# The first batch of an attention block taken in halves of its tokens, other first loads, and a changed layout for the row maxima

## The chip, the cores and the metric

One core of one Trainium2 chip runs the whole program. The metric is the device time of one execution in microseconds (us). TensorE (PE in the rows) multiplies matrices into PSUM, VectorE (DVE), ScalarE (ACT) and GpSimd (POOL) work on tiles, and SyncE (SP) issues all DMA transfers, one after the other, in the order in which they are written. Semaphores order the engines; there is no scheduler. Each engine runs its own list of instructions.

## The reference, cut to what matters

For each of 8 batches of 1024 tokens with 256 features:

```
h = layernorm(x) * (1 + ca) + sa                    # ca, sa, ga ... = silu(c) @ wmod, one row a batch
q, k, v = h @ Wq.T + bq, h @ Wk.T + bk, h @ Wv.T + bv        # 16 heads of 16
s = q @ k.T / 4 ;  p = softmax of s inside each 128x128 block, causal mask, masked blocks 0
o = softmax(p over all 1024 keys) @ v                # a second softmax over the first one's result
x = x + ga * (o @ Wo.T + bo)
h = layernorm(x) * (1 + cb) + sb
x = x + gb * spikes(relu(h @ Wfc.T)**2 @ Wproj.T)    # five steps of a spiking neuron, mean count
```

The first softmax needs the row maximum of every block; the second needs none, but its sums and a division.

## The kernel before, in words

The attention of one batch is four groups of four heads (a batch is a period of 36 steps, a group 9 steps, 288 steps in all). A step n is one unit of scores, 512 columns for each of four heads, and every engine has a function `step(n)`. In a step TensorE does: the products with v of the unit seven steps back (line 822), the column sums of the unit before (812), the spread of one over the sums (851), the scores of four heads (797, 800), three or four tiles of row maxima for the *next* group (`maxima`, 772, 775), and **pieces**: a transpose of normalised tokens (T1, line 682), a projection to q or k for 512 tokens (QK 0 to 7, line 706), a projection to v (V 0 to 3, line 691), the suffix sums of v (BH, BT), and for batches further back the output projection and the feed-forward. Tables (`FRONT`, `BACK`, `FIRST`, ...) name the step and the place in it of each piece; `FIRST` is that of the first period. Pieces and scores share two PSUM banks in turn, so a piece is emptied by ScalarE before the bank is used again, two items later.

A group's maxima: VectorE reduces 18 tiles of 128x1024 (line 1183) into `negmax`, splits it into a high and a low bf16 part (`split_maxima`, a CAST at line 1197 and a TENSOR_TENSOR at line 1199, both into `maxp`), TensorE turns `maxp` (line 785, called a turn here), ScalarE copies it to `m_sb` (1057), and four DMAs put it as extra rows under q. The scores of the next group wait for these rows. 33 turns happen: two for the first group, one for each of the 31 others.

```
negmax = sb("negmax", [P, QH, SLOTS])               # 4 heads, 42 slots
maxp = sb("maxp", [P, SLOTS, 2, QH], BF16)
hi, lo = (maxp[:, own, a, :].rearrange("p w h -> p h w") for a in range(2))
dve.tensor_copy(hi, negmax[:, :, own])
dve.tensor_tensor(lo, negmax[:, :, own], hi, ALU.subtract)
```

In front of step 0 stands a **front** for batch 0. SP loads x (1 MB), c, constants, wmod (1.5 MB), a one-hot table and the weights. VectorE takes the statistics of eight token tiles and normalises them; TensorE makes shift and scale columns from wmod (`columns_of(0)`, line 868), four transposes, QK 0 to 3 (both halves of the tokens for the first two groups' q and k), a bias product (882), the gate rows (887), `columns_of(1)`, QK 4 to 7. VectorE splits QK 0 to 3 in three bf16 parts each, SP stores them to DRAM and loads them back as stacks of 96 rows (`q_st`, `k_st`, 1024 columns for each head). Five tiles of maxima, a turn, five more tiles and V 0 and V 1 follow; eight more tiles stand in steps 0 and 1, and their turn at the end of step 1. The gate arithmetic stands on VectorE between the splits and the first tile. GpSimd copies the one-hot rows under k eight times and splits QK 4 to 7.

Of the kernel before, what the change touches and what calls it, by code (L numbers as in the profile page):

```python
# [8 lines left out]
ALU = mybir.AluOpType  # L9
# [4 lines left out]
P = 128  # L14
# [49 lines left out]
for _h in range(QH):  # L64
# [11 lines left out]
SECOND_AT = {2: 3, 3: 3, 4: 3, 5: 3, 6: 3, 7: 3}  # L76
# [5 lines left out]
FRONT = {(2, 1): ('T1', 0), (1, 0): ('T1', 1), (1, 1): ('T1', 2), (5, 0): ('T1', 3), (3, 1): ('QK', 0), (5, 1): ('QK', 1), (6, 0): ('QK', 2), (13, 0): ('QK', 3), (15, 0): ('QK', 4), (16, 1): ('QK', 5), (17, 0): ('QK', 6), (15, 1): ('V', 0), (19, 1): ('QK', 7), (24, 0): ('V', 1), (21, 1): ('V', 2), (29, 0): ('V', 3), (35, 0): ('BH', 0), (35, 1): ('BT', 0)}  # L82
BACK = {(8, 0): ('AT', 0), (8, 1): ('AT', 1), (9, 0): ('AT', 2), (12, 0): ('AT', 3), (10, 0): ('O', 0), (11, 0): ('O', 1), (12, 1): ('O', 2), (14, 0): ('O', 3), (18, 0): ('T2', 0), (18, 1): ('T2', 1), (20, 1): ('T2', 2), (24, 1): ('T2', 3), (19, 0): ('F1', 0), (20, 0): ('F1', 1), (21, 0): ('F1', 2), (23, 0): ('F1', 3), (26, 1): ('F1', 4), (27, 0): ('F1', 5), (27, 1): ('F1', 6), (28, 0): ('F1', 7), (32, 0): ('F1', 8), (32, 1): ('F1', 9), (33, 0): ('F1', 10), (34, 1): ('F1', 11), (38, 0): ('F1', 12), (39, 0): ('F1', 13), (40, 0): ('F1', 14), (40, 1): ('F1', 15)}
# [6 lines left out]
NEAR = {(39, 0): ("F1", 12), (39, 1): ("F1", 13), (41, 0): ("F1", 14), (41, 1): ("F1", 15)}  # L90
NEAR_QUANTA = {36: (0, 0, 0, 1), 37: (1, 1, 0, 1), 38: (2, 0, 3, 0), 42: (2, 2, 2, 2), 43: (2, 2, 2, 2)}
LATE = {(2, 0): ("AT", 0), (2, 1): ("AT", 1), (4, 0): ("O", 0), (4, 1): ("O", 1), (8, 0): ("AT", 2), (8, 1): ("AT", 3),
        (9, 0): ("T2", 0), (9, 1): ("T2", 1), (10, 0): ("O", 2), (10, 1): ("O", 3), (11, 0): ("F1", 0), (11, 1): ("F1", 1),
        (12, 0): ("F1", 2), (12, 1): ("F1", 3), (13, 0): ("F1", 4), (13, 1): ("F1", 5)}
# [80 lines left out]
PROLOGUE = [("T1", 0, n) for n in range(4)] + [("QK", 0, n) for n in range(8)] + [("V", 0, n) for n in range(2)]  # L175
# [71 lines left out]

def turns(n):
# [33 lines left out]
def score_slots():  # L282

    out, held, at = {}, [None, None], 0
    steps = [[*PROLOGUE[:12], ("turn", 0, 0), *PROLOGUE[12:]]]
    for n in range(LAST):
# [4 lines left out]
        steps.append([*begin, st[1], st[2], st[3], p[1], turn] if late_turn(n) else [*begin, st[1], turn, st[2], st[3], p[1]])  # L291
# [77 lines left out]
def build(nc, x, wqT, wkT, wvT, woT, bq, bk, bv, bo, wfcT, wprojT, cT, wmod, consts, out):  # L369
# [4 lines left out]
    with ExitStack() as ctx:  # L374
# [31 lines left out]
        negmax = sb("negmax", [P, QH, SLOTS])  # L406
# [28 lines left out]
        gate_sb, gate_t, gate_u = (ef[0:B, 2560 + 2 * D * n:2560 + 2 * D * (n + 1)] for n in range(3))  # L435
# [101 lines left out]
        def _(sp):  # L537
# [18 lines left out]
            def load_stacks(g):  # L556
# [3 lines left out]
                for par in range(2):  # L560
# [1033 lines left out]
```

## Time and profile before

| what | value |
|---|---|
| median of 3 runs, lowest, highest | 2343.7, 2340.61, 2345.05 us |
| the profiled execution: time, span | 2340.14, 2338.3 us |
| busy share of the span: PE, DVE, ACT, POOL | 93%, 75%, 66%, 49% |
| mean granted clock of TensorE | 0.992 of full speed |

The profiled execution is 3.6 us under the median of the runs, and 1.84 us of its time lie outside the span.

### The profile page before, as it was taken

The page shows a single profiled execution, that of the slowest core. Times are in us where ns is not written, and L with a number is a line of the kernel's source. Part 1 is how long each engine was busy: PE and PEld are TensorE (multiplying, and loading weights), DVE is VectorE, ACT ScalarE, POOL GpSimd, SP SyncE. Part 2 cuts the span into 40 slices and gives each one's busy share as a digit, 9 for nine tenths or more (in the row PEclk, how much of TensorE's full clock was granted, in tenths as well). Part 3 has the DMA queues.
Part 4 walks back from the last instruction along what each step waited for, and adds up shares of the span by engine and source line. Part 5 has one row for each costly group of instructions (what it writes and reads, how often), then busy time and mean ns, then how long its engine had stood idle before and what let it go on. Part 6 is the DMA issues. An engine that isn't in the chain of part 4 may idle for free.

```text
span 2338.3 us, 47111 instructions
## 1 busy us (share of the span) xinstructions
PE 2184.4 (93%) x19388; PEld 1242.1 (53%) x19388; DVE 1748.5 (75%) x2115; ACT 1541.8 (66%) x2157; POOL 1137.6 (49%) x1070
## 2 busy tenths in 40 slices
PE   6889889999999999999998999999999999989998
PEld 4444344465555555455554655545555565545567
DVE  7887888768787676886778777786877767788466
ACT  2577677766667667676777766776667766667741
POOL 3153133545664456644676257663576544443540
PEclk9999999999999999999999999999999999999999
DMA  5233122211122113121133102231022211101000
GB/s 188 64 116 89 48 62 75 84 48 39 53 64 84 53 35 91 49 61 53 35 91 95 50 18 60 66 109 48 9 70 78 84 31 51 33 21 32 7 28 25
DMA packets 114066, 140.25 MB, mean 60 GB/s; under 512 B 8648, under 2 KB 86760, under 8 KB 113856
## 3 DMA queue, kind: packets, MB, share of 16 engines
q1 hardware_dynamic: 113856, 137.24, 20.7%
q8 instruction: 157, 2.57, 0.5%
q14 instruction: 53, 0.43, 0.1%
HBM read 74.28 MB, written 58.74 MB: 57 GB/s over the span
## 4 chain that ended last, share of the span: by engine, by line
PE 79%; DVE 12%; ACT 5%; issue 2%; DMA 1%; SPq 0%; ACTq 0%
PE pv L822 11%; PE sums L812 9%; PE score L797 9%; PE score L742 9%; PE ring L772 9%; PE sums L754 9%; DVE e L1205 5%; PE score L691 5%; PE score L706 4%; DVE negmax L1183 4%; PE ring L851 4%; PE score L800 2%; PE ring L775 2%; PE score L682 2%; ACT e L1066 2%
## 5 line engine op out<-in xcount | busy, mean ns | idle before, releaser
L1066 ACT ACTIVATE e<-score 128x512 f32<-128x512 f32 x1152 | 672.0, 595 | 374.2 <-PE score L800 202.3
L1205 DVE TENSOR_TENSOR e<-ring,e 128x1024 f32<-128x1024 f32 x576 | 681.3, 1224 | 276.3 <-PE ring L851 275.8
L1183 DVE TENSOR_REDUCE negmax<-ring 128x8 f32<-128x1024 f32 x576 | 681.4, 1220 | 138.2 <-PE ring L775 127.4
L1071 ACT ACTIVATE e<-e 128x2048 f32<-128x2048 f32 x288 | 548.8, 1906 | 4.1 <-DVE e L1205 4.1
L797 PE MATMUL score<-q_st,k_st 112*128 112x512 bf16 (+3 forms) x1536 | 458.8, 330 | 56.8 <-ACT e L1066 21.9
L772 PE MATMUL ring<-k_st,q_st 96*128 96x512 bf16 (+3 forms) x1664 | 387.7, 318 | 46.3 <-DVE e L1205 24.1
L1514 POOL TENSOR_SCALAR r_p<-r_b,ab 128x256 bf16<-128x256 f32 x96 | 89.6, 934 | 539.0 <-DVE r_b L1211 539.0
L822 PE MATMUL pv<-e,v 128*17 128x512 f32 (+3 forms) x3072 | 312.7, 494 | 1.3 <-DVE o_t L1223 1.3
L812 PE MATMUL sums<-e,d_ones 128*32 128x256 f32 x4608 | 304.6, 383 | 1.3
L797 PEld LDWEIGHTS score<-q_st,k_st 112*128 112x128 bf16 x1536 | 147.6, 97 | 246.5 <-issue 119.5
L1493 POOL TENSOR_TENSOR gT<-gT 128x512 f32<-128x512 f32 x112 | 117.2, 1050 | 326.0 <-ACT gT L1039 326.0
L754 PE MATMUL sums<-w_proj,gT 128*128 128x256 f32 x896 | 257.6, 394 | 4.4 <-DVE r_b L1209 3.5
L742 PE MATMUL score<-hT,w_fc 128*128 128x256 f32 x1024 | 244.6, 384 | 2.7 <-ACT e L1066 1.4
L812 PEld LDWEIGHTS sums<-e,d_ones 128*32 128x32 f32 x4608 | 148.2, 111 | 178.6 <-issue 97.8
L772 PEld LDWEIGHTS ring<-k_st,q_st 96*128 96x128 bf16 x1664 | 149.0, 99 | 160.7 <-DVE e L1205 53.2
L775 PE MATMUL ring<-mask_q,id_b 128*128 128x128 bf16 x1024 | 222.2, 222 | 0.0
L742 PEld LDWEIGHTS score<-hT,w_fc 128*128 128x128 f32 x1024 | 190.2, 191 | 35.0 <-ACT e L1066 8.5
L800 PE MATMUL score<-id_b,mask_q 128*128 128x128 bf16 x1024 | 192.8, 220 | 0.0
L754 PEld LDWEIGHTS sums<-w_proj,gT 128*128 128x128 f32 x896 | 150.3, 192 | 32.6 <-DVE r_b L1209 6.6
L1505 POOL TENSOR_SCALAR below<-n 128x512 bf16<-128x512 f32 x104 | 154.9, 1490 | 6.8
L1039 ACT ACTIVATE gT<-score 128x512 f32<-128x512 f32 x112 | 66.9, 597 | 125.0 <-PE score L742 125.0
L775 PEld LDWEIGHTS ring<-mask_q,id_b 128*128 128x128 bf16 x1024 | 100.5, 98 | 52.2 <-issue 3.7
(148 smaller groups left out, 2544.4 us busy)
## 6 DMA issues: line engine op xcount, KB each, us to landing
q_st<-q_parts SPq DMA_DIRECT2D x31, 768.0 KB, 6.0
k_st<-k_parts SPq DMA_DIRECT2D x31, 768.0 KB, 8.7
q_parts<-qk_p SPq DMA_DIRECT2D x30, 384.0 KB, 2.6
k_parts<-qk_p SPq DMA_DIRECT2D x28, 384.0 KB, 2.6
x_in<-in_x SPq DMA_DIRECT2D x8, 1024.0 KB, 5.6
q_parts<-qk_p SPq DMA_DIRECT2D x30, 256.0 KB, 2.9
x_res<-in_x SPq DMA_DIRECT2D x30, 256.0 KB, 4.5
k_parts<-qk_p SPq DMA_DIRECT2D x28, 256.0 KB, 2.9
```

The lines of the kernel that those rows point to most:

```text
L742: mm = pe.matmul(ps[:, HALF * i:HALF * i + HALF], w_fc[:, k, P * f:P * f + P], (last_h if r == LB else hT2)[:, k, HALF * c:HALF * c + HALF ...
L754: mm = pe.matmul(sums[:, HALF:HALF + D], gT[:, f, P * i:P * i + P], w_proj[:, f, :], start=(n > NUNIT and f == 0), stop=(f == NF - 1), ski ...
L772: mm = pe.matmul(slot[:, c:stop], q, k_st[0:KROWS, g % 2, hh, c + shift:stop + shift], start=True, stop=not own, skip_group_check=True)
L775: mm = pe.matmul(slot[:, diag:diag + P], id_b[:, :], mask_q[:, :], start=False, stop=True, skip_group_check=True)
L797: mm = pe.matmul(slot[:, c:c + qb - qa], k_st[0:KROWS + MROWS, g % 2, hh, P * j:P * j + P], q_st[0:KROWS + MROWS, g % 2, hh, qa:qb], start ...
L800: mm = pe.matmul(slot[:, c:c + P], mask_q[:, :], id_b[:, :], start=False, stop=True, skip_group_check=True)
L812: mm = pe.matmul(sums[32 * hh:32 * hh + 32, 0:HALF], d_ones[:, 2 * TRI - 1 - row:2 * TRI + 31 - row], e[:, m % ES, hh, HALF * c:HALF * c + ...
L822: mm = pe.matmul(pv[32 * hh:32 * hh + VW, qa - at:qb - at], v1[:, b % 2, j, QH * g + hh, :], e[:, m % ES, hh, c:c + qb - qa], start=start, ...
L1066: act.activation(e[:, n % ES, hh, :], score[SCORE_SLOT["st", n, hh][0]][:, :], ACT.Exp, scale=DK ** -0.5).then_inc(e1_done, 1)
L1071: act.activation(v, v, ACT.Exp).then_inc(e2_done, 1)
L1183: dve.tensor_reduce(negmax[:, hh:hh + heads, at:at + NB // heads], slot[:, :].rearrange("p (h a n) -> p h a n", h=heads, n=P), AX_X, ALU.m ...
L1205: dve.tensor_tensor(v, ring[no % 2][:, :].rearrange("p (i n) -> p i n", i=2), v, ALU.mult).then_inc(ring_free, 1)
```

## The change

- **Front by halves.** x comes as two loads of four token tiles. Norm, transposes and projections go (first half) T1 0, T1 1, QK 0, QK 2, (second half) T1 2, T1 3, QK 1, QK 3. The parts of QK 0 and QK 2 are stored and loaded as stacks of 512 columns, then those of QK 1 and QK 3. The first five tiles of maxima read the first 512 columns alone.
- **Loads.** c has a semaphore of its own; wmod comes as its first third (0.5 MB) and, after the q and k weights and the second half of x, as the rest.
- **One-hot rows.** GpSimd copies once; two DMAs copy the other seven.
- **Places.** Six constant copies go from VectorE to ScalarE; the bias splitting from VectorE to GpSimd; the gate arithmetic from before the first tile to behind the fifth, with SP's store of the gates, the load of batch 1 and the stores of QK 4 to 7 behind it. The gate rows use another PSUM bank.
- **Pieces.** A step has four places for pieces, one behind each head's scores; places 0 and 1 of the old tables are now 0 and 3. `FIRST` is new: V 2 moves from step 2 to step 1; T1 of batch 1 from steps 10 and 11 to 9, 10 and 12; QK 0 to 7 from steps 12 to 19 (place 0) to 11, 12, 13, 14, 15, 21, 22 and 30 at places 1, 3, 3, 1, 1, 2, 0, 2; V 0 to 3 from steps 20 to 23 to 18, 20, 23, 24; BH and BT from 26 to 35. In group 1 the 18 tiles go 3, 4, 2, 1, 4, 4 to steps 2 to 7 instead of 3 to each.
- **Layout.** `negmax` is slots by heads instead of heads by slots, for every group.

```
-SECOND_AT = {2: 3, 3: 3, 4: 3, 5: 3, 6: 3, 7: 3}
+SECOND_AT = {2: 3, 3: 4, 4: 2, 5: 1, 6: 4, 7: 4}
-for _k in range(8):
-    FIRST[12 + _k, 0] = ("QK", 1, _k)
+    (10, 1): ("T1", 1, 0), (10, 3): ("T1", 1, 1), (11, 1): ("QK", 1, 0), (12, 2): ("T1", 1, 3), (12, 3): ("QK", 1, 1),
...
+PROLOGUE = [("T1", 0, 0), ("T1", 0, 1), ("QK", 0, 0), ("QK", 0, 2), ("T1", 0, 2), ("T1", 0, 3), ("QK", 0, 1), ("QK", 0, 3)]
...
-        negmax = sb("negmax", [P, QH, SLOTS])
+        negmax = sb("negmax", [P, SLOTS, QH])
...
-            load_x(0)
-            sp.dma_start(c_T, cT).then_inc(mod_in, 16)
-            sp.dma_start(wmod_sb, wmod.rearrange("(k p) n -> p k n", p=P)).then_inc(mod_in, 16)
+            sp.dma_start(x_in[:, 0:half, :], x_rows[:, 0, 0:half, :]).then_inc(xin_in, 16)
+            sp.dma_start(c_T, cT).then_inc(c_in, 16)
+            sp.dma_start(wmod_sb[:, :, 0:2 * D], wmod_rows[:, :, 0:2 * D]).then_inc(mod_in[0], 16)
...
+            for n in (0, 2):
+                store_parts(0, n)
+            sp.wait_ge(onehot, 1)
+            one_hot = k_st[own, 0, 0, :].unsqueeze(1)
+            sp.dma_start(k_st[own, 0, 1:QH, :], one_hot.to_broadcast([MROWS, QH - 1, S])).then_inc(onehot_copied, 16)
+            sp.dma_start(k_st[own, 1, :, :], one_hot.to_broadcast([MROWS, QH, S])).then_inc(onehot_copied, 16)
+            first_stacks(0)
+            for n in (1, 3):
+                store_parts(0, n)
+            first_stacks(1)
+            load_maxima(0, range(NB // 2))
             sp.wait_ge(gates_made, 1)
             sp.dma_start(gate_dram, gate_sb).then_inc(gates_stored, 16)
-            for n in (4, 5):
-                store_parts(0, n)
-            load_maxima(0, range(NB // 2))
             load_x(1)
-            for n in (6, 7):
+            for n in (4, 5, 6, 7):
                 store_parts(0, n)
...
-                dve.tensor_reduce(negmax[:, hh:hh + heads, at:at + NB // heads], ...
+                dve.tensor_reduce(negmax[:, at:at + NB // heads, hh:hh + heads].rearrange("p w h -> p h w"), ...
-                hi, lo = (maxp[:, own, a, :].rearrange("p w h -> p h w") for a in range(2))
+                hi, lo = (maxp[:, own, a, :] for a in range(2))
-                dve.tensor_copy(hi, negmax[:, :, own]).then_inc(max_hi, 1)
+                dve.tensor_copy(hi, negmax[:, own, :]).then_inc(max_hi, 1)
-                dve.tensor_tensor(lo, negmax[:, :, own], hi, ALU.subtract).then_inc(max_lo, 1)
+                dve.tensor_tensor(lo, negmax[:, own, :], hi, ALU.subtract).then_inc(max_lo, 1)
```

The order on TensorE in the front, before: the columns (ring<-e), all transposes, then QK 0 to 3, the bias product, the gate rows, the second columns, QK 4 to 7 and the first tile of maxima.

```order
L868 MATMUL ring<-e 128x8 x8
L682 MATMUL score<-id_f,x_in 128x128 x16
L706 MATMUL score<-hT,w_q 128x512 x4
L706 MATMUL score<-hT,w_k 128x512 x4
L882 MATMUL pv<-w_o,e 32x256 x2
L887 MATMUL ring<-e 8x256 x4
L868 MATMUL ring<-e 128x8 x8
L706 MATMUL score<-hT,w_q 128x512 x4
L706 MATMUL score<-hT,w_k 128x512 x4
L772 MATMUL ring<-k_st,q_st 128x128
```

The same stretch of TensorE in the change:

```order
L894 MATMUL ring<-e 128x8 x8
L706 MATMUL score<-id_f,x_in 128x128 x8
L730 MATMUL score<-hT,w_q 128x512 x2
L730 MATMUL score<-hT,w_k 128x512 x2
L706 MATMUL score<-id_f,x_in 128x128 x8
L730 MATMUL score<-hT,w_q 128x512 x2
L730 MATMUL score<-hT,w_k 128x512 x2
L910 MATMUL pv<-w_o,e 32x256 x2
L916 MATMUL sums<-e 8x256 x4
L730 MATMUL score<-hT,w_q 128x512 x4
L894 MATMUL pv<-e 128x8 x8
L730 MATMUL score<-hT,w_k 128x512 x4
```

The first half's q and k now stand ahead of the second half's transposes; all the rest still stands ahead of the first tile.

The order on TensorE at the second turn, from the last tile of step 1 to the first tile of step 2, before (score<-w_v,hT is V 2):

```order
L772 MATMUL ring<-k_st,q_st 128x256 x5
L785 MATMUL score<-id_b,maxp 64x128 x4
L812 MATMUL sums<-e,d_ones 32x256 x8
L691 MATMUL score<-w_v,hT 128x256 x4
L772 MATMUL ring<-k_st,q_st 128x128
```

In the change (the two V pieces are V 2 and V 3):

```order
L798 MATMUL ring<-k_st,q_st 128x256
L715 MATMUL score<-w_v,hT 128x256 x4
L798 MATMUL ring<-k_st,q_st 128x256 x4
L811 MATMUL score<-id_b,maxp 64x128 x4
L838 MATMUL sums<-e,d_ones 32x256 x8
L715 MATMUL score<-w_v,hT 128x256 x4
L798 MATMUL ring<-k_st,q_st 128x128
```

V 2 stands ahead of the last tile of step 1, and V 3, which stood at the end of step 2, takes its place.

The order on VectorE around the split of a later group, before:

```order
L1183 TENSOR_REDUCE negmax<-ring 128x8 x2
L1183 TENSOR_REDUCE negmax<-ring 128x4x2
L1197 CAST maxp<-negmax 128x4x42
L1199 TENSOR_TENSOR maxp<-negmax,maxp 128x4x42
L1157 BN_STATS ln_stats<-x_res 128x6 x2
```

In the change:

```order
L1199 TENSOR_REDUCE negmax<-ring 128x8 x2
L1199 TENSOR_REDUCE negmax<-ring 128x4x2
L1213 CAST maxp<-negmax 128x42x4
L1215 TENSOR_TENSOR maxp<-negmax,maxp 128x42x4
L1173 BN_STATS ln_stats<-x_res 128x6 x2
```

Nothing moves here: the inner dimension of the two instructions is four heads that lie side by side in both tiles, where it was 42 slots that lie side by side in `negmax` and 16 bytes apart in `maxp`. From step 36 on this is the only difference on any engine.

## Rows read from the trace of the kernel before

**Rows 1.** Windows: length, us busy on PE, PEld, DVE, ACT, POOL; clock, DMA share, GB/s.

```profile
12.67:38.80 26.13, 25.99 (x92) 15.19 (x92) 22.70 (x46) 11.96 (x18) 11.51 (x12) 1.00 0.45 145
32.14:36.00 3.86, 3.86 (x10) 1.71 (x9) 3.76 (x10) 1.86 (x4) 0.87 (x1) 1.00 1.01 341
43.00:58.90 15.90, 13.17 (x64) 8.10 (x62) 11.33 (x11) 1.61 (x3) 6.32 (x6) 0.68 0.49 163
83.60:121.50 37.90, 31.17 (x336) 13.25 (x334) 37.01 (x56) 24.11 (x39) 11.38 (x12) 0.95 0.04 9
121.50:188.00 66.50, 59.49 (x534) 27.77 (x534) 49.95 (x51) 50.88 (x72) 30.66 (x30) 0.97 0.43 129
188.00:248.40 60.40, 54.78 (x576) 28.22 (x576) 45.94 (x46) 43.79 (x62) 16.47 (x18) 1.00 0.26 79
248.40:307.00 58.60, 47.20 (x494) 20.42 (x492) 52.93 (x75) 39.85 (x56) 12.90 (x15) 0.97 0.14 34
578.00:858.00 280.00, 268.69 (x2420) 153.56 (x2418) 210.85 (x247) 192.83 (x271) 157.19 (x146) 1.00 0.21 60
```

**Rows 2.** Timeline of the front: start us, duration us, engine, line, instructions [idle before <-releaser].

```profile
11.60 0.22 ACT L1085 ACTIVATE e<-e 128x16 f32<-128x16 f32 x1 [9.61 <-DMA e<-in_wmod]
12.67 3.55 PE L868 MATMUL ring<-e 128*128 128x8 f32 x16 [12.67 <-DVE e L1336]
20.13 3.68 PE L706 MATMUL score<-hT,w_q 128*128 128x512 f32 x8
29.88 1.95 PE L868 MATMUL ring<-e 128*128 128x8 f32 x16
40.04 0.22 PE L772 MATMUL ring<-k_st,q_st 96*128 96x128 bf16 x1 [1.24 <-DMA k_st<-k_parts]
40.35 0.48 DVE L1380 MEMSET pv<- 128x512 f32 x1
```

**Rows 3.** Timeline of steps 0 to 2.

```profile
59.80 0.68 SPq L564 DMA_DIRECT2D q_st<-q_parts  x1
65.55 4.62 DVE L1183 TENSOR_REDUCE negmax<-ring 128x8 f32<-128x1024 f32 x4 [0.77 <-PE ring L775]
73.80 2.46 PE L691 MATMUL score<-w_v,hT 128*128 128x256 f32 x8
76.09 0.22 PE L772 MATMUL ring<-k_st,q_st 96*128 96x128 bf16 x1
81.88 1.22 DVE L1183 TENSOR_REDUCE negmax<-ring 128x8 f32<-128x1024 f32 x1 [1.51 <-PE ring L775]
```

**Rows 4.** DMA issues of 54 to 62 us: KB each, us to landing.

```profile
k_st<-k_parts SPq DMA_DIRECT2D x1, 768.0 KB, 11.2
```

**Rows 5.** Busy us of step 17, columns as in rows 1.

```profile
178.70:188.00 9.30, 7.85 (x62) 2.90 (x61) 5.65 (x7) 7.12 (x12) 3.49 (x3) 1.00 0.68 184
```

**Rows 6.** The split's instructions, whole trace: duration ns min/median/max, forms.

```profile
L1197 DVE CAST maxp<-negmax x33: 308/607/1268, 49.6 to 2156.4; 128x168 bf16<-128x168 f32 x31, 128x64 bf16<-128x64 f32 x1, 128x104 bf16<-128x104 f32 x1
L1199 DVE TENSOR_TENSOR maxp<-negmax,maxp x33: 443/920/1630, 50.0 to 2157.0; 128x168 bf16<-128x168 f32 x31, 128x64 bf16<-128x64 f32 x1, 128x104 bf16<-128x104 f32 x1
```

**Rows 7.** Waits of 300 to 2240 us: total us, times, longest.

```profile
PE score L785 <- DVE maxp L1199: 14.1, 13, 1.5
```

**Rows 8.** Timeline of one split beside GpSimd, 697 to 704 us.

```profile
698.89 1.17 POOL L1480 TENSOR_TENSOR qk_p<-qk_f,qk_p 128x512 bf16<-128x512 f32 x1
700.14 1.21 POOL L1482 TENSOR_TENSOR qk_f<-qk_f,qk_p 128x512 f32<-128x512 f32 x1
699.19 1.27 DVE L1197 CAST maxp<-negmax 128x168 bf16<-128x168 f32 x1
700.49 1.62 DVE L1199 TENSOR_TENSOR maxp<-negmax,maxp 128x168 bf16<-128x168 f32 x1
```

**Rows 9.** Contiguous instructions of the same kinds: busy us, mean ns, idle before.

```profile
L1330 DVE CAST id_b<-e 128x128 bf16<-128x128 f32 x1 | 0.2, 221 | 0.0
L1302 DVE TENSOR_TENSOR e<-e,x_res 128x256 f32<-128x256 f32 x4 | 1.7, 424 | 0.1
```

More of the change, by code:

```diff
@@ L117, in placed @@
 def placed(n):
-    out = [None, None]
+    out = [None] * QH
     b, at = divmod(n, PERIOD)
-    for k in range(2):
+    for k in range(QH):
         if b == 0 and (at, k) in FIRST:
@@ L245, with first_no @@
         RING_NO["o", turned_out(_n)[0], int(turned_out(_n)[1][0] > 0)] = len(RING_NO)
+def first_no(r, half=0):
+    return r + 1 if r else half
 def turns(n):
@@ L284, in score_slots @@
     out, held, at = {}, [None, None], 0
-    steps = [[*PROLOGUE[:12], ("turn", 0, 0), *PROLOGUE[12:]]]
+    steps = [[*PROLOGUE[:13], ("turn", 0, 0), *PROLOGUE[13:]]]
     for n in range(LAST):
@@ L762, in maxima @@
                     pe.wait_ge(first_stack[k], 32)
+                elif g == 0 and k in range(FIRST_TILES, FIRST_TILES + 3 * QH, 3):
+                    pe.wait_ge(first_stack[(k - FIRST_TILES) // 3], 64)
                 elif g and k == 0:
@@ L915, in step @@
                     one_over_sums(n - LAG_R, 1)
-                if piece_first(n) and first:
-                    piece(first)
+                if piece_first(n) and p[0]:
+                    piece(p[0])
                 if mixed(n):
@@ L1095, in _ @@
             take_turned(0, range(NB // 2))
-            for item in PROLOGUE[12:]:
-                take(item)
-            act.wait_ge(gates_stored, 16)
-            act.wait_ge(cols_ready, 2)
+            take(PROLOGUE[13])
             def step(n):
                 b, s = divmod(n, PERIOD)
-                first, second = placed(n)
+                p = placed(n)
                 t = n // TRI - 1
@@ L1356, in _ @@
-            dve.memset(one[:, :], 1.0)
-            dve.memset(b_out[:, :], 0.0)
-            for n in range(4):
+            first_half_norm(0)
+            dve.wait_ge(consts_in, 16)
+            dve.tensor_copy(id_f[:, :], c_sb[:, C_ID:C_ID + P])
+            dve.tensor_copy(id_b[:, :], c_sb[:, C_ID:C_ID + P]).then_inc(ready, 1)
+            lower, upper = slice(0, NB // 2), slice(NB // 2, NB)
+            newton(first_no(0), aggr1, exp1_done, newton1, mv1, ln_b, rstd1, lower)
+            normalise(first_no(0), range(4), x_in, mv1, rstd1, newton1, xn1[0])
@@ L1359, in _ @@
+            take_columns(0)
+            first_half_norm(1)
+            newton(first_no(0, 1), aggr1, exp1_done, newton1, mv1, ln_b, rstd1, upper)
+            normalise(first_no(0, 1), range(4, NB), x_in, mv1, rstd1, newton1, xn1[1])
+            for n in (0, 2, 1, 3):
                 split_first(n)
+            for k in range(FIRST_TILES):
+                maxima(0, k)
             dve.wait_ge(mod_product, 3)
-            dve.tensor_copy(gate_sb, ring[1][0:B, BANK:BANK + 2 * D]).then_inc(mod_own, 1)
+            dve.tensor_copy(gate_sb, sums[0:B, 0:2 * D]).then_inc(mod_own, 1)
@@ L1408, in step @@
                     invert(t)
-                first, second = placed(n)
-                if first and first[0] == "O":
-                    take_output(first)
+                p = placed(n)
+                for item in p[:2]:
+                    if item and item[0] == "O":
+                        take_output(item)
                 tiles = tiles_of(n)
@@ L1414, in step @@
                     maxima(g, k)
-                if second and second[0] == "O":
-                    take_output(second)
+                for item in p[2:]:
+                    if item and item[0] == "O":
+                        take_output(item)
                 if turned_out(n):
```

294 lines of the change are left out of this document (140 added, 154 removed), and 4 rows, old and new, of the table FIRST.

## The prediction, made before the run

> **What bounds the kernel now.** I read the busy time by stretch first, then the timeline of the front and of steps 1 and 2, the DMA issues there, the split of the maxima and what waits for it, and last the price of like instructions on contiguous data. Everything is measured inside the profiled execution of before, 2340.14 us; the median of the runs is 3.6 us above it, the mean of all four executions is 2342.4, 2.3 above it.
>
> The stretches of [rows 1] are: the front's matmuls, the gate arithmetic, the end of the front, then cuts at the first exponential of steps 3, 9, 18, 27 and 36, and one whole period. In the steady period TensorE is busy 268.69 of 280 us: it is the bound, and only its idle 11.31 us (4.0%) can go. In the first period it differs by stretch. Steps 3 to 8 are VectorE's (37.01 of 37.90 busy). Steps 9 to 17 have TensorE idle 7.0 us, 18 to 26 5.6, 27 to 35 11.4. The front is a chain: wmod lands at 11.6, VectorE makes silu(c), TensorE begins at 12.67 [rows 2] and then works without a gap to 38.8 (25.99 of 26.13 us [rows 1]); it waits 1.24 us for the stacks, and the first tile starts at 40.04 [rows 2]. The first exponential of step 0 comes at 58.9, where the third window ends [rows 1].
>
> **Term 1, the front.** The old start is gated by the first 2.5 MB of loads (x 1, wmod 1.5), 11.6 us. The new one needs 0.5 MB of x and 0.5 MB of wmod. By the bytes alone that is 11.6 x 1/2.5 = 4.6 us; a fixed part of some 2 us makes it 2 + 9.6 x 0.4 = 5.8; the order of arrival can add the small constants. I take 6.3 for the first columns on TensorE, 6.4 earlier (bounds 4.6 and 8: 8.1 and 4.7 earlier).
>
> The 26.1 us of work ahead of the first tile stay; the order only interleaves them. Halves add waits that the old order had covered: transposes wait for a norm of four tiles, QK 0 for ScalarE's emptying of two transposes, and the second half again; I estimate 3.1 us together (0 to 5). The granted clock has no record in the first part, but the columns' 16 products took 3.55 us at 12.67 and 1.95 at 29.88 [rows 2], so the start runs slowly; more work now begins earlier. I give that 0.7 us; its ends are 0 and 1.6, the difference of the two rows. So QK 7 ends near 6.3 + 26.1 + 3.1 + 0.7 = 36.2, instead of 38.8. The stacks of the first half are by then some 3 us old, their stores having begun behind two QKs less; the 1.24 us wait for them goes too. The first tile then starts 40.04 - 36.2 = 3.8 earlier.
>
> From there I go forward with VectorE: the first reduction begins 0.8 after its tile, as 40.04 to 40.35 + 0.48 show [rows 2], at 37.0; five tiles at 1.22 [rows 3] end at 43.1 if the stacks are there (in the old order they still came in, and the clock is 0.68 in the stretch behind [rows 1]); the split of 64 elements, 0.31 + 0.44 [rows 6], ends at 43.8. Then stands the gate arithmetic: ten instructions, 3.76 us [rows 1], and the clearing of pv, 0.48 [rows 2]. It was hidden ahead of the first tile, under TensorE's QK 4 to 7; behind the fifth tile nothing covers it, since TensorE's next five tiles need the banks that VectorE empties. Together 4.24; the window also holds the end of a split; I count 3.9, to 47.7. Four more reductions, 4.9, bring the tenth tile's bank, 52.6, and its matmuls, the scores and the first exponential 0.8 later, 53.4: 5.5 us earlier than 58.9. Ends: 7.5 earlier if half of the gate arithmetic finds cover behind the turn, 3 if the norm's waits are long. The seven one-hot copies that leave GpSimd bring QK 4 to 7's splits forward, which nothing in the front waits for; the constant copies go to ScalarE, which is busy 11.96 of 26.13 us [rows 1].
>
> **Term 2, steps 0 to 2.** VectorE sets step 1: four reductions in 4.62 us, without a gap [rows 3]. V 2 ahead of the last tile puts up to 2.46 us [rows 3] of TensorE before it, of which most lies inside the reductions' time; I count +0.9. V 3 then takes V 2's place between the second turn and the first tile of step 2 (no change), and step 2 loses a V, where VectorE stood 1.51 us for a tile [rows 3]: -1.5. Together with a shorter split (0.3) that is -0.9. On the other side, SP now issues load x(1) and the stores of QK 4 to 7 together behind the gates, and batch 0's second stacks after them. The old ones were issued from 59.80 on [rows 3] and landed 11.2 us after [rows 4], that is 71; the first tile that needs them ran at 76.09 [rows 3]. With the whole program 5.5 us earlier it is needed by 70.6. If the issue keeps its distance, the landing is at 65.5 and hidden; with 1 MB of x in the same queues before it, at most another 11.6 x 1/2.5 = 4.6 us, 70.1: just in time. I add 0.4 and take -0.5 (-2 to +2.5).
>
> **Term 3, the new pieces table.** A QK costs 1.84 us (3.68 for two [rows 2]). QK 5 leaves steps 9 to 17, so that stretch has 1.84 us less of TensorE work, and the pieces no longer stand in the first place of eight steps running: step 17, with a piece ahead of its scores, took 9.30 us for 7.85 of work [rows 5]. I take -2.8. Steps 18 to 26 win QK 5, lose QK 7 and BH and BT, and spread the rest: -1.7 of their 5.6 us idle. Steps 27 to 35 receive QK 7, BH and BT, with 11.4 us of idle TensorE [rows 1] but VectorE 52.93 of 58.6; I count +0.5. Sum -4. The ends: both first stretches at the steady 4.0% idle, 59.49 / 0.96 = 62.0 and 54.78 / 0.96 = 57.1, -7.8; or the idle only changes its place, 0 to +1. The group's tiles 3, 4, 2, 1, 4, 4 leave the 18 reductions of VectorE's stretch as they are: 0.
>
> **Term 4, the layout.** The median CAST takes 607 ns, the TENSOR_TENSOR 920, the longest 1268 and 1630 [rows 6]. With contiguous data a CAST of 128 elements takes 221 ns, a TENSOR_TENSOR of 256 takes 424 [rows 9], so 168 elements are worth between 221 and 290 (221 x 168 / 128) and between 278 and 424: I take 0.25 and 0.34, with runs of four elements instead of 168. Saving 0.36 + 0.58, about 0.9 us a turn. On the path lies what TensorE waits for: the turn stood 14.1 us behind the split, 13 times in the 27 turns or so between 300 and 2240 us, at most 1.5 [rows 7]. Each wait can shrink by 0.9 or by its own length; the mean is 1.08, and the short ones give less than 0.9, so 13 x 0.9 = 11.7 is too much and I take 9 (0 to 14.1).
>
> Contention speaks against more. In [rows 8] the CAST began inside GpSimd's TENSOR_TENSOR, which ended at 700.06, and ended itself at 700.46, 0.40 after it; the next ended at 702.11, 0.76 after GpSimd's second, 701.35. So 0.87 + 0.86 us of that split was waiting for GpSimd, no layout takes it away, and 0.40 and 0.76 (less than the medians) is what the instruction itself needed. By the row the longest splits keep 1.7 us, and this is why I don't take 14. The Trainium skill, "SBUF — State Buffer", section "Who interferes with whom", states it as a rule: VectorE and GpSimd share a pair of ports that is locked for a whole instruction, the loser blocks, and a TENSOR_TENSOR with two SBUF inputs is among those that contend; by that rule a GpSimd instruction already begun is waited out whatever the layout, and the trace agrees here (0.40 and 0.76 us after the end). The same page's note on cachelines (section "Door 1: The DMA port swizzle") wants two or more hits in a 16-byte line for full rate; by it four bf16 heads side by side are cheap and one per line, as before, is dear, as the medians against [rows 9] also say.
>
> The reductions pay for it: each now scatters its 8 results 16 bytes apart. No row shows that. From the split's own strided price, (920 - 340) / 168 = 3.5 ns an element, it is up to 28 ns for each of 576 reductions, 16 us of VectorE; the lower end is 0, since the write lies behind 1024 elements read in 1.22 us. In the steady period VectorE is busy 211 of 280 us [rows 1], so most would be covered; I take 0.
>
> **Sum.** -5.5 - 0.5 - 4 - 9 = -19. From 2340.1 that is 2321; from the mean of the four executions, 2342.4, it is 2323, which I give.
>
> **Rivals.** *The layout gives nothing*: the waits at the turn are those behind GpSimd, or the work before the split moves up to fill them. For it: the lock rows above, and that 14 of 27 turns don't wait at all; against it: 607 and 920 are medians, without GpSimd, and dearer than [rows 9]. Then 2332. *The table only moves idle time*: in steps 27 to 35 VectorE has no room, and QK 7 just before batch 1 begins may be late. Then 2327. *The late stacks*: if the four stores and x cost more than 4.6 us ahead of the stacks, step 2 waits: 2325 to 2327. *More than counted*: all 14.1 us of waits go and the table brings -7.8: 2323 - 5 - 4 = 2314. *Slower*: the reductions' scattered write. It decides if it costs more than 19 us / 576 = 33 ns each, with all of it on the path; slower by over 0.2% needs 41 ns. At 50 ns, 29 us, the time is 2352. Against it: 28 ns is my upper bound, and VectorE has 25% of idle time.
>
> **Chances.** As forecast 0.50; layout gives nothing 0.13; table gives nothing 0.12; late stacks 0.09; more 0.11; slower 0.05. 0.2%, 4.7 us, is about what a measurement of this kernel can tell from no change. Only the slower rival, and the first two rivals together (2336) with a front that ends at its weak bound, come within it: faster 0.88, same 0.07, slower 0.05. The likeliest case's own range, with the four terms' bounds not all at one end, is 2314 to 2331; to hold 8 in 10 with the rivals I take 2308 to 2336.
>
> **What would show it.** Right: TensorE's first columns at about 6.3; the first exponential at 53.4; the gate arithmetic with TensorE idle beside it behind the fifth tile; step 3 starting 6 us earlier; steps 9 to 26 in 122 us or so instead of 126.9, and 27 to 35 about as long; a CAST near 0.25 and a TENSOR_TENSOR near 0.34 us at median, with long ones still where GpSimd is inside an instruction; TensorE's wait at the turn 5 us instead of 14.1; a reduction still 1.22 us. Wrong: a first exponential after 56; step 36 less than 6 us earlier, which means that front or table failed; a steady period that is still 280 us with shorter splits, which means that the turn's wait was not the limit; a reduction of 1.25 us or more.

## The result, and the profile after

The changed kernel takes 2335.14 us (median of 6 executions, 2329.72 to 2337.19) against 2344.4 (2340.61 to 2347.42): a ratio of 0.9957, 95% interval 0.9945 to 0.9970. Run once more beside other executions of before it came to 2334.41, 0.9968 (0.9956 to 0.9980). So it is faster by 7 to 10 us; 2323 was forecast, 19 to 21 us faster. The profiled executions differ by less, 2338.3 and 2333.8 us of span: that of before is one of its fastest executions, and the sections below say what differs.

These are windows of the changed kernel, cut at the first exponentials of its own steps 3, 9, 18, 27 and 36, then the same period as before and the one behind it (columns as in [rows 1]):

```profile
core 0: us, PE busy (x) PEld busy (x) DVE busy (x) ACT busy (x) POOL busy (x), PEclk, DMA share, GB/s
78.70:116.60 37.90, 30.98 (x335) 13.38 (x332) 35.45 (x56) 23.87 (x39) 11.42 (x12) 0.95 0.02 6
116.60:186.70 70.10, 60.83 (x536) 28.93 (x536) 50.51 (x51) 48.90 (x68) 26.95 (x27) 0.95 0.42 124
186.70:246.20 59.50, 53.25 (x526) 26.70 (x524) 45.45 (x46) 43.66 (x60) 16.50 (x18) 1.00 0.23 66
246.20:306.00 59.80, 49.83 (x544) 22.46 (x542) 52.37 (x75) 41.74 (x58) 16.31 (x18) 0.97 0.17 45
575.70:854.40 278.70, 268.62 (x2420) 153.24 (x2418) 208.58 (x247) 193.00 (x270) 156.64 (x146) 1.00 0.22 61
854.45:1134.91 280.46, 270.39 (x2420) 153.94 (x2418) 208.65 (x247) 192.92 (x270) 156.70 (x146) 0.99 0.21 60
```

Against [rows 1]: step 3 begins 4.9 us earlier (78.7 for 83.6), steps 3 to 8 take the same 37.90, steps 9 to 17 take 3.6 us more, 18 to 26 0.9 less, 27 to 35 1.2 more. At step 36 only 1.0 of the 4.9 is left. From there to the end another 3.5 are won. From first exponential to first exponential the five full periods of steps 72 to 251 take 280.02 us each in the trace before; in the changed kernel two of them take 278.8, 1.2 less with TensorE's own work unchanged, and the other three 280.3 to 280.5, a little more than before.

**The front.** The timeline (start, duration, engine, line, instructions, idle time before) answers to [rows 2]:

```profile
7.18 3.58 PE L894 MATMUL ring<-e 128*128 128x8 f32 x16 [7.18 <-DMA e<-in_wmod]
14.09 3.75 PE L730 MATMUL score<-hT,w_q 128*128 128x512 f32 x4 [0.96 <-ACT hT L1014]
37.87 0.22 PE L798 MATMUL ring<-k_st,q_st 96*128 96x128 bf16 x1
38.69 5.75 DVE L1199 TENSOR_REDUCE negmax<-ring 128x8 f32<-128x1024 f32 x5 [8.39 <-PE ring L801]
45.92 0.38 PE L811 MATMUL score<-id_b,maxp 128*64 128x128 bf16 x4 [1.05 <-DVE maxp L1215]
45.70 0.67 DVE L1380 COPY e<-sums 8x512 f32<-8x512 f32 x1
49.71 0.48 DVE L1393 MEMSET pv<- 128x512 f32 x1 [0.25 <-DVE modc L1340]
50.11 5.99 DVE L1199 TENSOR_REDUCE negmax<-ring 128x8 f32<-128x1024 f32 x5
```

TensorE starts 5.5 us earlier (7.18 for 12.67), needs 30.7 us to the first tile (27.4 before, its wait for the stacks included), and no stack is waited for. VectorE stands idle for 8.39 us ahead of the first tile, and then does the gate arithmetic from 45.70 to 50.11, 4.4 us, while the next tiles wait. The first exponential comes at 55.4: 3.5 us earlier.

**The split of the maxima.** Its two instructions over the trace (ns min/median/max), and TensorE's wait at the turn between 300 and 2240 us (total, times, longest), beside [rows 6] and [rows 7]:

```profile
L1213 DVE CAST maxp<-negmax x33: 194/308/1241, 44.5 to 2152.0; 128x168 bf16<-128x168 f32 x31, 128x64 bf16<-128x64 f32 x1, 128x104 bf16<-128x104 f32 x1
L1215 DVE TENSOR_TENSOR maxp<-negmax,maxp x33: 267/334/1286, 44.7 to 2152.3; 128x168 bf16<-128x168 f32 x31, 128x64 bf16<-128x64 f32 x1, 128x104 bf16<-128x104 f32 x1
L1199 DVE TENSOR_REDUCE negmax<-ring x576: 1162/1218/1230, 38.7 to 2150.7; 128x8 f32<-128x1024 f32 x192
```

```profile
PE score L811 <- DVE maxp L1215: 5.6, 6, 1.2
```

The medians fell from 607 to 308 and from 920 to 334 ns, the wait from 14.1 us in 13 turns to 5.6 in 6, 8.5 us. The reductions with their scattered result still take 1218 ns at median.

The split of [rows 8], with GpSimd beside it:

```profile
696.62 1.17 POOL L1495 TENSOR_TENSOR qk_p<-qk_f,qk_p 128x512 bf16<-128x512 f32 x1
697.86 1.16 POOL L1497 TENSOR_TENSOR qk_f<-qk_f,qk_p 128x512 f32<-128x512 f32 x1
696.93 0.96 DVE L1213 CAST maxp<-negmax 128x168 bf16<-128x168 f32 x1
697.92 1.28 DVE L1215 TENSOR_TENSOR maxp<-negmax,maxp 128x168 bf16<-128x168 f32 x1
```

The CAST ends 0.10 us behind GpSimd's first instruction (697.79), the TENSOR_TENSOR 0.18 behind the second (699.02); before, it was 0.40 and 0.76. The part spent waiting for GpSimd stays, the part behind it shrinks, 0.88 us together. The Trainium skill, "SBUF — State Buffer", section "Who interferes with whom", says that VectorE and GpSimd lock a shared pair of ports for a whole instruction; these four rows agree.

**The clock.** The granted clock of two steps of the same kind, 89 and 125 (the last of the second group in two successive periods), in the changed kernel and then in the kernel before:

```profile
698.30:707.20 8.90, 7.18 (x71) 3.83 (x70) 5.99 (x17) 6.63 (x10) 4.01 (x4) 1.00 0.32 106
977.10:987.70 10.60, 8.88 (x71) 4.54 (x70) 6.00 (x17) 6.64 (x11) 4.22 (x5) 0.84 0.26 88
```

```profile
700.60:710.10 9.50, 7.14 (x71) 3.83 (x70) 6.23 (x17) 6.60 (x10) 4.14 (x4) 1.00 0.30 99
980.60:990.10 9.50, 7.14 (x71) 3.82 (x70) 6.23 (x17) 6.62 (x10) 4.13 (x4) 1.00 0.29 98
```

In the changed kernel the same 71 instructions of TensorE take 1.7 us longer in the second step, where the clock was granted at its lower level (1.2 of 2.4 GHz) from 980.8 to 984.2. The trace has three such stretches between 430 and 2070 us, at 980.8, 1260.7 and 1540.6; the trace of before has none there. What TensorE did ahead of the first one: a pause at the turn, and another one 1 us later for the bank of the next scores, then a projection at the lower clock:

```profile
978.13 0.61 PE L811 MATMUL score<-id_b,maxp 128*64 128x128 bf16 x8 [0.88 <-DVE maxp L1215]
979.91 0.39 PE L823 MATMUL score<-q_st,k_st 112*128 112x512 bf16 x1 [0.79 <-ACT m_sb L1075]
980.40 3.40 PE L730 MATMUL score<-hT,w_q 128*128 128x512 f32 x4
```

Before, TensorE stood longer at the same turn, and the same projection takes 1.98 us:

```profile
982.27 0.61 PE L785 MATMUL score<-id_b,maxp 128*64 128x128 bf16 x8 [1.52 <-DVE maxp L1199]
984.05 0.39 PE L797 MATMUL score<-q_st,k_st 112*128 112x512 bf16 x1 [0.79 <-ACT m_sb L1057]
984.54 1.98 PE L706 MATMUL score<-hT,w_q 128*128 128x512 f32 x4
```

Three times 1.7 is 5.1 us, and 8.5 - 5.1 = 3.4: about what the two traces differ by from step 36 on (3.5).

### The profile page after: what moved, and what is told of

It reads as the page before. It is cut to its first block, busy times and chain, and to the rows that moved or that the text cites. A ratio compares the mean times of both kernels' runs of the same rounds, so it can differ in the third digit from the quotient of the medians.

```text
span 2333.8 us, 47131 instructions
## 1 busy us (share of the span) xinstructions
PE 2189.7 (94%) x19388; PEld 1241.7 (53%) x19388; DVE 1723.8 (74%) x2110; ACT 1543.1 (66%) x2165; POOL 1130.6 (48%) x1067
## 4 chain that ended last, share of the span: by engine, by line
PE 82%; DVE 11%; ACT 5%; issue 1%; DMA 1%; SPq 0%; ACTq 0%; DVEq 0%
PE pv L848 11%; PE sums L838 10%; PE ring L798 10%; PE score L823 10%; PE score L766 9%; PE sums L778 9%; PE score L730 5%; DVE e L1221 5%; PE score L715 5%; PE ring L877 4%; DVE negmax L1199 3%; PE score L826 2%; PE ring L801 2%; ACT e L1084 2%; PE score L706 2%
## 5 line engine op out<-in xcount | busy, mean ns | idle before, releaser
L1221 DVE TENSOR_TENSOR e<-ring,e 128x1024 f32<-128x1024 f32 x576 | 677.3, 1217 | 280.2 <-PE ring L877 278.8
```

The costliest lines, as they stand in the source:

```text
L1221: dve.tensor_tensor(v, ring[no % 2][:, :].rearrange("p (i n) -> p i n", i=2), v, ALU.mult).then_inc(ring_free, 1)
```

## The experiments

Theory to begin with: the front brings 4.9 us to step 3, the pieces table loses 3.9, the layout brings 8.5 us and low clock takes part of it back. Rivals: the layout brings only 3.5; the loss in steps 9 to 17 is not the table's. All ratios are to the kernel before; "low" counts the stretches of low clock in the trace between 430 and 2070 us.

| kernel | median us | ratio (95%) | low | first exponential, step 3, 36 |
|---|---|---|---|---|
| changed | 2335.14 | 0.9957 (0.9945-0.9970) | 3 | 55.4, 78.7, 306.0 |
| changed, again | 2334.41 | 0.9968 (0.9956-0.9980) | 3 | 55.6, 78.8, 303.0 |
| layout alone | 2339.08 | 0.9986 (0.9977-0.9995) | 3 | 59.1, 83.4, 309.2 |
| changed, old pieces | 2333.34 | 0.9963 (0.9951-0.9976) | 3 | 56.0, 80.2, 305.9 |
| changed, late feed-forward weights | 2335.64 | 0.9968 (0.9956-0.9981) | 3 | 56.2, 80.2, 303.1 |
| before, again | 2339.94 (one) | - | 1 | 59.0, 83.7, 306.6 |
| changed, gates early | 2334.58 | 0.9964 (0.9953-0.9975) | 3 | 52.8, 80.0, 304.8 |
| gates early, V 1 later, late weights | 2336.09 | 0.9971 (0.9961-0.9980) | 4 | 53.1, 78.4, 302.1 |
| changed, filler | 2330.66 | 0.9951 (0.9939-0.9964) | 0 | 56.3, 80.6, 303.6 |
| layout, filler | 2335.12 | 0.9962 (0.9948-0.9976) | 0 | 59.9, 84.2, 313.7 |
| front alone | 2338.82 | 0.9982 (0.9970-0.9995) | 1 | 55.1, 79.6, 301.4 |
| before, filler | 2343.82 | 0.9996 (0.9986-1.0006) | 0 | 60.4, 85.2, 309.4 |
| all mended | 2326.95 | 0.9925 (0.9909-0.9940) | 0 | 53.2, 75.2, 298.1 |

**The changed kernel again.** 

> The changed kernel once more. In its first trace steps 36 to the end are 3.5 us shorter than before although TensorE's wait at the turns fell by 8.5 us, and three stretches of low clock stand at 980.8, 1260.7 and 1540.6 us that before does not have. Theory: these stretches are of the single execution, so another trace shows another number of them and its span moves by about 1.7 us for each. Rival: they are a fixed property of the new order and stand at the same places again. Median by both about 0.9955 of before.

Three low stretches again, two at the same places of the program (1257.5 and 1537.4) and one at 697.7 instead of the third: the place is fixed, which of the five periods has one is not. Steps 9 to 35 took 186.2 us here for 189.4 in the first trace, by the clock too: single traces differ there by 3 us.

**The layout alone.** The kernel before with

```
-negmax = sb("negmax", [P, QH, SLOTS])
+negmax = sb("negmax", [P, SLOTS, QH])
-hi, lo = (maxp[:, own, a, :].rearrange("p w h -> p h w") for a in range(2))
+hi, lo = (maxp[:, own, a, :] for a in range(2))
```

and the accesses that follow from it. 

> The kernel before with the new layout of the maxima alone. Theory: the wait at the turns falls from 14.1 to about 5.6 us and the time by 8 us, 0.9965. Rival: the gain is only the 3.5 us that the two traces differ by from step 36 on, 0.9985. Second rival: the whole gain of the change is the layout and the rest is worth nothing, 0.9957 or less. A reduction 1.22 us by all.

0.9986, 3.3 us (1.2 to 5.4): the rival's 3.5, not 8. The wait did fall (5.3 us in 6 turns), and the trace has three low stretches at 983.3, 1263.2 and 1543.0, at the same steps as the changed kernel. Steps 89 and 125 in this kernel:

```profile
700.70:709.60 8.90, 7.19 (x71) 3.83 (x70) 5.99 (x17) 6.63 (x11) 4.01 (x4) 1.00 0.32 106
979.50:990.10 10.60, 8.89 (x71) 4.57 (x70) 5.99 (x17) 6.64 (x11) 4.27 (x5) 0.84 0.26 88
```

With the old layout this step took 9.50 us at full clock in either place; with the new one it is 0.6 better or 1.1 worse. The full periods take 278.8 us without a stretch (two of them) and 280.1 to 280.5 with one (three), for 280.0 before: the shorter wait is won in full where the clock stays up, and lost again where it falls.

**The old pieces in the changed kernel.** 

> The changed kernel with batch 1's pieces at the old steps (9 on), V 2 and V 3 and the maxima's tiles as changed. Theory: the new table loses what steps 9 to 35 lost, 3.9 us, so this is 3 to 4 us faster than the changed kernel, 0.994 of before; steps 9 to 17 take 66 us. Rival: the loss is the wait for the k stack in step 10 (1.6 us, and the low clock behind it), which comes from the steps ahead of it being shorter and not from the table; then steps 9 to 17 stay at 69 to 71 us and the time is that of the changed kernel or 1 to 2 us more, 0.996.

```
-    (10, 1): ("T1", 1, 0), (10, 3): ("T1", 1, 1), (11, 1): ("QK", 1, 0), ...
+    (10, 0): ("T1", 1, 0), (10, 3): ("T1", 1, 1), (11, 0): ("T1", 1, 2), (11, 3): ("T1", 1, 3),
+for _k in range(8):
+    FIRST[12 + _k, 0] = ("QK", 1, _k)
...
```

0.9963 against 0.9957 and 0.9968: no difference that intervals of some 3 us to either side can show, so the table's 4 us of loss are not there, and no gain is seen. Step 10 takes 11.9 us here too, at a clock of 0.71, and TensorE waits 1.9 us in it for the k stack:

```profile
122.70:134.60 11.90, 9.69 (x77) 5.51 (x76) 6.05 (x6) 5.58 (x8) 0.83 (x2) 0.71 0.68 214
...
PE ring L801 <- DMA k_st<-k_parts: 1.9, 1, 1.9
```

The rival holds in that the wait is not the table's. The stack's buffer is free only with group 0's last scores. In the changed kernel's first trace the k stack was issued at 115.86 and landed 8.6 us later, and TensorE was ready for it 7.1 us after the issue. In the first trace of before it read the stack 8.7 us after the issue (119.77 to 128.50) and did not wait, since a low clock from 122.6 to 126.0 had held it in step 9. But the wait is not the change's either: 13 of the 14 traces have it, among them the second one of before (0.5 us), before with the filler, which is the same program up to there (1.4), and the layout alone (2.1). Only the first trace of before lacks it, and with the old front and table steps 9 to 17 take from 66.5 to 70.4 us in five traces, so the 3.6 us that they seem to lose against [rows 1] are no more than single traces differ by.

**The feed-forward weights later.** 

> The changed kernel with the two loads of the feed-forward weights (2 MB) issued at step 14 instead of right behind group 2's stacks. Theory of the wait: the k stack, 8.6 us from issue to landing, lands in 5 to 6 us, TensorE's 1.6 us wait in step 10 goes with most of the low clock behind it, step 10 falls from 11.7 to 7 to 8 us, 0.994 of before. Rival: the pieces table is the cause, and step 10 stays at 11 us, 0.9957.

```
-                if n == 10:
+                if n == 14:
                     sp.dma_start(w_fc[:, :, :], ...)
```

Step 10, and the wait in it:

```profile
122.30:130.40 8.10, 6.79 (x77) 4.10 (x76) 5.98 (x6) 5.54 (x8) 0.12 (x1) 1.00 0.15 32
...
PE ring L798 <- DMA k_st<-k_parts: 0.9, 1, 0.9
```

Half right. The stack landed 8.1 us after its issue, for 8.6 in the changed kernel: the weights hardly slowed it, and the expected 5 to 6 was wrong. The wait is 0.9 us for 1.6, the clock stays at 1.00 in step 10, and the step takes 8.1 for 11.7 and 9.9 in the two traces of the changed kernel. In the time nothing shows (0.9968), and the trace has a low stretch at 291.6 that the others have elsewhere.

**The kernel before again.** 

> The kernel before once more, for a second trace. Its first trace has no stretch of low clock between 430 and 2080 us, and it was the fastest of its executions but one; with the new layout every trace has three of five possible ones there. Theory: it has some of them too, at the step behind the turn of the fourth group of a period, and its time is above 2340.14 by about 1.6 us for each. Rival: it has none there again, and the new layout brings them.

One stretch there, at 982.9, and 2339.94 us, no more than the trace without any. So the kernel before does have them at this place, but one in two traces, and the front alone, with the old layout too, has one more: 2 of 15 periods in all. With the new layout and no filler every one of seven traces has three or four, 22 of 35 periods.

**The gates early.** VectorE's block from the copy of the gate rows to the clearing of pv goes ahead of the first tile, with a wait for the second columns ahead of its reading of pv's bank:

```
 for n in (0, 2, 1, 3):
     split_first(n)
+dve.wait_ge(mod_product, 3)
+dve.tensor_copy(gate_sb, sums[0:B, 0:2 * D]).then_inc(mod_own, 1)
+...
+dve.memset(pv[:, :], 0.0).then_inc(pv_cleared, 1)
 for k in range(FIRST_TILES):
     maxima(0, k)
```

> The changed kernel with the gate arithmetic and the clearing of pv moved back ahead of the first tile, where VectorE stands idle for 8.4 us. Theory: the 4.4 us that it takes behind the fifth tile go from VectorE, but TensorE's V 1 holds the sixth tile until 48.1 us, so the first exponential comes 1.5 us earlier, 53.9 instead of 55.4. Rival: the gates' place costs the full 4.4 us, 51. Second rival: the tiles wait for the second half's stacks and nothing changes. By the time alone: 0.996 of before, not to be told from the changed kernel.

The first exponential came at 52.8, 2.6 to 2.8 us earlier than in the two traces of the changed kernel (three more with the same front have it at 56.0 to 56.3), between the two expectations: the gates' place did cost time. But step 3 begins at 80.0, later than the changed kernel's 78.7. TensorE waited in step 2 for the second k stack, which is issued behind batch 1's x and four stores:

```profile
PE ring L798 <- DMA k_st<-k_parts: 3.1, 1, 3.1
```

**Gates early, V 1 later, late weights.** 

> As the one with the gates moved back, and V 1 behind the eighth tile instead of ahead of the sixth, and the feed-forward weights at step 14. Theory: the sixth tile starts at about 46.2, VectorE reduces without a gap, the first exponential comes at 52.5, 3 us before the changed kernel's, and step 10 takes 8 us; 4 to 5 us faster than the changed kernel in all, 0.9945. Rival: the stacks of the second half land at 46 or later and the front gains only 1.5 us.

```
-            piece(PROLOGUE[13])
-            for k in range(FIRST_TILES, BEGIN_TILES):
+            for k in range(FIRST_TILES, BEGIN_TILES - 2):
                 maxima(0, k)
+            piece(PROLOGUE[13])
+            for k in range(BEGIN_TILES - 2, BEGIN_TILES):
+                maxima(0, k)
```

The tiles begin at 46 as expected, the first exponential at 53.1, and again step 2 stands for the k stack (2.0 us); step 3 at 78.4. No gain in time (0.9971), with four low stretches in the trace.

**The filler.** Ahead of the wait for the split, for the fourth group of a period:

```
+                if g >= 6 and g % NQ == 2:
+                    for k in range(12):
+                        pe.matmul(bank[:, 0:P], mask_q[:, :], id_b[:, :], start=True, stop=True, ...)
                 pe.wait_ge(max_lo, turn_no(g, blocks) + 1)
```

> The changed kernel with 12 small matmuls of constants (0.6 us, into the bank that the turn then overwrites) in TensorE's wait ahead of the turn of the fourth group of each period. They add nothing to the result. Theory: the low clock behind this turn follows the 0.9 us pause ahead of it, so the stretches at 417, 698, 978, 1258, 1538 and 1818 us go, about 5 us less, 0.9945 of before. Rival: the pause of 0.8 us behind the turn is enough, or the pauses are not the cause: still three stretches there, 0.9965.

The theory holds: no low stretch between 110 and 2070 us. Over all executions the mean granted clock is 0.994 to 0.996, for 0.990 to 0.993 of the changed kernel. Steps 89 and 125 both take 9.30 us, 0.4 more than the undisturbed 8.90 and 1.3 less than the disturbed 10.60:

```profile
694.30:703.60 9.30, 7.99 (x83) 4.50 (x82) 5.98 (x17) 6.63 (x11) 4.00 (x4) 1.00 0.29 100
973.10:982.40 9.30, 7.99 (x83) 4.31 (x82) 5.98 (x17) 6.36 (x10) 4.00 (x4) 1.00 0.30 100
```

The timeline shows where the 0.4 us come from:

```profile
974.10 0.84 PE L811 MATMUL score<-id_b,mask_q 128*128 128x128 bf16 x12 [0.47 <-ACT e L1088]
974.87 0.63 PE L815 MATMUL score<-id_b,maxp 128*64 128x128 bf16 x8
976.68 0.39 PE L827 MATMUL score<-q_st,k_st 112*128 112x512 bf16 x1 [0.80 <-ACT m_sb L1079]
```

The 12 matmuls wait 0.47 us themselves, until ScalarE has read the bank, and then take longer than what is left of the pause, so the turn comes some 0.4 us later than without them. They shorten the first pause to 0.47 us and leave the second, 0.80 us, as it is. Whether fewer of them would do at less cost was not tried.

By time it is 0.9951, below every kernel without it, though its interval touches theirs.

**Layout and filler.** 

> The kernel before with the new layout and the 12 filler matmuls. Theory: the layout is worth its 8.5 us of shorter waits, and the low clock behind the fourth group's turn takes some 5 of them back; without these stretches 2331 to 2333.5, 0.9955. Rival: filler and layout don't add up, 0.998 to 0.9986.

0.9962 against 0.9986 of the layout alone: layout and filler together bring 8.9 us (5.6 to 12.2) where the layout alone brought 3.3, and the mean granted clock of the executions is 0.991 to 0.994 for 0.987 to 0.992. That 8.9 is so near the 8.5 of the waits is partly luck, since the filler has its own price of 0.4 us a turn. The traces are finer than the times: every one of the five full periods now takes 279.2 us, 0.8 less than before, 0.4 more than an undisturbed one and some 1.2 less than a disturbed one without the filler:

```profile
581.41:860.58 279.17, 269.50 (x2432) 153.85 (x2430) 208.70 (x247) 192.94 (x270) 156.47 (x146) 1.00 0.22 60
```

**The front alone.** The changed kernel with the layout, the pieces from step 9 and the tiles' numbers as before. 

> The changed kernel with the old layout, the old pieces from step 9 on and the old numbers of tiles in steps 2 to 7: the front, with V 2 and V 3, alone. Theory: front and steps 0 to 2 bring 4.9 us to step 3, and step 10 gives 2 to 4 of them back in the wait for the k stack: 0.9985 to 0.9990. Rival: the front's 4.9 us stay, 0.998; second rival: nothing is left, 1.000.

0.9982, 4.2 us (1.2 to 7.0), the first rival's value; step 10 took 8.6 us here. Front and layout add up to 0.9968, which leaves the table nothing that these intervals can show (the changed kernel: 0.9957 and 0.9968).

**Before with the filler.** 

> The kernel before with the 12 filler matmuls alone, in waits of 1.5 us. Theory: its executions fall in two groups, near 2340 and near 2344.5, and the low clock behind that turn makes the upper one; with the filler all come near 2340, median 0.999. Rival: no difference, 1.000, since its two traces show no and one such stretch.

0.9996: no difference, the rival. The executions still spread from 2339 to 2347, so what spreads them isn't this stretch. It goes along with the clock even so: of the 57 executions of before that ran beside these experiments, the ten shortest (2339.1 to 2339.9) have a mean granted clock of 0.993, the ten longest (2345.2 to 2349.9) one of 0.988 to 0.991. Where it falls in the long ones no trace shows, as both traces of before are of short ones (2340.1 and 2339.9).

**All mended.** Gates early, V 1 later, late weights, filler, and on SP

```
+            for n in (4, 5):
+                store_parts(0, n)
             load_maxima(0, range(NB // 2))
-            sp.wait_ge(gates_made, 1)
-            sp.dma_start(gate_dram, gate_sb).then_inc(gates_stored, 16)
-            load_x(1)
-            for n in (4, 5, 6, 7):
+            for n in (6, 7):
                 store_parts(0, n)
```

with the gates' store and batch 1's x behind the second stacks in step 0. 

> The changed kernel with gates early, V 1 behind the eighth tile, the feed-forward weights at step 14, the 12 filler matmuls ahead of the fourth group's turn, and on SP the stores of QK 4 and 5 ahead of the maxima's rows, those of QK 6 and 7 behind them, and the gates' store and batch 1's x behind the second stacks. Theory: the earlier front was lost again in step 2, where TensorE waited 2 to 3 us for the second k stack; with the stack issued 5 us earlier step 3 begins at 75 instead of 78.5 to 80, and with the filler the time is 7 to 8 us below the changed kernel: 0.993 of before. Rival: the second turn and VectorE set step 2 then, step 3 stays after 77.5 and the time is that of the filler alone, 0.9951.

0.9925, 17.3 us faster than before (medians), and by the ratios 7 to 10 below the changed kernel; what each of the mends brings of it was not separated. Step 1 takes 11.1 us where the same kernel without SP's new order (and without the filler, which begins behind step 36) took 14.1, step 3 begins at 75.2, and step 2's tile waits for no DMA.

## Why the prediction was wrong, point by point

The direction was right; the size was wrong, above all in two of the four terms. 2335.14 lies inside the stated 2308 to 2336, at its slow end. That is luck: the prediction came to 2336 for a layout and a table that both give nothing, and the layout did shorten the wait.

**Term 4, the layout, -9: the main miss.** The step that failed is the price: the sum counted each us of shorter wait at the turn as a us won, and put TensorE's clock behind the turn at nothing. The wait shrank as computed (8.5 us for 9; medians 308 and 334 ns for the 250 and 340 assumed), the lock of GpSimd took its part as the prediction had it from [rows 8], and the scattered reductions cost nothing. The wait also lay on the path: a period without a low stretch is 1.2 us shorter, about the 8.5 us divided by the seven periods in which they were counted. But 3.3 us arrived. The rest went into lower clock: three stretches of 1.7 us behind the fourth group's turn, shown by the layout alone (0.9986, three stretches) against layout and filler (0.9962, none), and by the periods of 278.8 and 280.4 us in one trace. The pause of 0.88 us that stays at that turn had no price in the sum; a second one of 0.79 us follows it, and the clock fell behind the two. The prediction had the clock only in the front's term. Its sign for a wrong term, a steady period that is still 280 us with shorter splits, came in three of five periods, but not for the reason that it gave: the turn's wait was the limit.

**Term 3, the pieces table, -4: measured 0.** The old pieces in the changed kernel give the same time (0.9963). The step that failed is that idle TensorE in [rows 1] shrinks where a piece leaves it. Steps 9 to 17, for which -2.8 was counted, took 66.5 to 70.1 us in the seven traces with the new table and 66.5 to 70.4 in the seven with the old one. Steps 18 to 26 did get shorter, 59.4 or 59.5 us for 60.4 or 60.5, by 0.9 where 1.7 was counted, and steps 27 to 35 longer, 58.4 to 58.7 for 57.3 to 57.6 where no low clock falls into them. That is the rival "only moves idle time". Why the idle time of steps 9 to 17 stays was not found. The 4.7 us that step 10 lost in the changed kernel's first trace looked like the table's, and this theory fell: the old pieces lose the same there. It is the wait for group 2's k stack with low clock behind it, which the kernel before has too.

**Term 1, the front, -5.5: -3.5.** The sign and the mechanism held. TensorE's first columns began at 7.18 for 6.3 assumed, the work to the first tile took 30.7 us for 29.9, the gate arithmetic 4.4 for 3.9, together 2.2 us where 2.0 are missing; TensorE's V 1 stood ahead of the sixth tile. The gates' own exposure is confirmed: moved back, the first exponential is 2.6 to 2.8 us earlier.

**Term 2, steps 0 to 2, -0.5: -1.4** (4.9 at step 3 less 3.5). The late stacks, a rival at 0.09, did not yet bind in the changed kernel; in the one with the gates early they did at once (3.1 us), so a faster front would have lost part of its gain there.

From the medians: front 4.2 and layout 3.3 are 7.5 us of the 7 to 10 measured; the table is 0 within some 4 us.

Three things stay open. Why the shorter pause (0.88 us, for 1.52 before) brings the low clock more often than the longer one was not settled: the filler shows that occupying part of the pause ends it, not why the old one passed. What spreads before's executions over some 10 us was not found; the mean granted clock goes along with it, and the filler doesn't change it. And for the gain of the late weights the measurement is too coarse.

## What to carry to other kernels

A wait of TensorE that is shortened but not removed is not yet time won: look at the granted clock of the step behind it in several executions, and if it falls there, try harmless matmuls in the pause, which here cost 0.4 us in a step where the clock stayed up and gave back 1.3 in one where it fell. Idle time in a stretch is no gain until a wait in it is named that the move removes. Before a loss in one stretch is put down to the change, look at that stretch in a second trace of the kernel before. When a front is made earlier, list every DMA whose issue hangs on SP's order and put the one needed first ahead; here that order decided whether 2.7 us of earlier start survived two steps.

## What the runs showed of the hardware that was not expected

Two pauses of TensorE of some 0.88 and 0.79 us, 1 us of work apart, were followed by 3.4 us at the lower clock in three or four of five periods in each of seven traces; with a first pause of 1.52 us it happened in 2 of fifteen periods, and with 12 matmuls of 0.07 us each in the first pause, which left 0.47 us of it, in none of fifteen. A stack load of 768 KB that 2 MB of other loads follow on the same queue lands after 8.6 us, and without them after 8.1: what is issued behind a transfer delayed it little.
